# Two expert tiles begun ahead of the last two blocks' rows, and all ordered steps in a new order

## The chip, the cores and the metric

The kernel runs on one core of one Trainium2 chip. The metric is device time in microseconds (us). Before the change three timed runs gave 394.88, 397.08 and 398.47, a median of 397.08. All arithmetic is in float32.

## The reference

The input is x of 8 batches of 112 rows of 256 values (896 rows). Three layers follow one another, each as x = layernorm(x + layer(x)):

- attention with one head: scores of 112 x 112 for each batch.
- a cross and self attention block: 16 heads of 16 values against a context of 375 rows, then 16 heads against the rows themselves, then a GELU feed-forward of 256 to 1024 to 256; each of the three has a residual and a layernorm with gain and shift.
- a routed feed-forward of 8 experts. This is what the change touches:

```python
scores = feats @ centroids.T
expert = argmax(scores, axis=1)              # one of 8 experts for each of the 896 rows
alpha  = sigmoid(sum(feats * centroids[expert]))
h      = (x - mean) * rsqrt(var + eps) * gamma[expert] + beta[expert]
y      = x + relu(h @ W1[expert].T + b1[expert]) @ W2[expert].T + b2[expert]
out    = alpha * y + (1 - alpha) * x
```

The routing follows from the fixed inputs. Worked out with the reference, the rows of each expert are 77, 185, 60, 155, 126, 101, 115, 77. Of the first 640 rows (blocks 0 to 4), 52 go to expert 0 and 166 to expert 1.

## The kernel before, in words

**Two halves.** Everything up to the routing is a list of some 650 short steps with names such as `ct` or `f2`. The string `ORDER` writes their order out, and `steps()` numbers them. Each engine (TensorE as PE, VectorE as DVE, ScalarE as ACT, GpSimd as POOL) walks the same list in its own block and does its own part of every step; a step in which an engine has no part costs it nothing. So `ORDER` fixes the order of work on every in-order engine at once. Behind the list comes fixed code for the expert tiles. SP issues most loads from a queue of its own with waits written by hand.

**The step names that matter here.** Letters a, c and s are the first attention, the cross and the self attention. Then, by block of 128 rows (seven blocks, 0 to 6): `f1` and `f2` are the two layers of the GELU feed-forward (L729, L739), `zf`, `zb`, `zn` normalise a block (DVE L1062, L1002, L1071), `zx` transposes it (PE L538, DVE L1012), `sc` scores it against the centroids and picks the expert (PE L745, DVE L1078 to L1099), `rk` ranks each row within its expert and computes its slot (PE L753 and L754, DVE L1107 to L1115), `al` finishes alpha and lets POOL scatter the 128 rows to `x_slots` in HBM (L1466). `sb` 7 ends the last batch's self attention; POOL's two adds for it are L1480 and L1483. `wm` is four matmuls that compute nothing (L778), put where PE would stand idle. `tot` counts rows per expert (L768). PSUM outputs pass through a ring of two banks (`out_slot`) that DVE frees.

**Slots and tiles.** Each expert has 128 slots, tile t being expert t for t below 7. Rows ranked past 128 go into parts of 32 rows, and four parts make one mixed tile, which runs as tile 7 and always runs; further mixed tiles run only when more than four parts are used. A mixed tile's weights are fetched by POOL with gathers.

**Tile 0 is begun early.** When blocks 0 to 4 have been scattered, SP loads the first 128 slots (`xs_early`, L474). `en` (DVE L1126) normalises them, `ei` transposes them (PE L763) and applies gain and shift (ACT L1342, into `xsT`), and eight `first` steps do the first layer (PE L546, four instructions each). Blocks 5 and 6 (the last `LATE` = 2) are scattered only after that load. `room` makes this sound: it raises expert 0's count to 128 if it is below, so that later rows of expert 0 cannot take a slot of the loaded tile and go to a part instead. In the order before, the list ends with `wm en al rk ei tot first*8`.

**Behind the list** PE does `second_layer(0)` (L557), `tile_transposed(1)` (L566), and then, for t from 1 to 8, first layer of t, transpose of t + 1, second layer of t. DVE does `place_rest` (L1140 to L1156), `normalise_tile(1)` (L1187), `base_tile(0)` (L1205), and then gain, normalise, finish (L1250), add (L1239) and base steps in a fixed pattern, with `name_parts` (L1167 to L1176) after t = 0. SP loads tiles 1 to 8 (L485) once all seven scatters have landed.

**The weights of the experts** overwrite the weights of finished stages. SP loads experts 5 to 7 (L471, three loads of 2 MB) after `move_rows(7)`, which waits for POOL's second add of `sb` 7.

## Time and profile before

| | us |
|---|---|
| median of three runs | 397.08 |
| the three runs | 394.88, 397.08, 398.47 |
| time of the profiled execution | 395.12 |
| its span, from first to last instruction | 393.2 |
| PE busy in it | 378.5 |
| DVE busy | 261.6 |
| ACT busy | 241.2 |
| POOL busy | 126.8 |

The page is one profiled execution. Its first part gives busy time by engine; a busy PE is not a PE at its peak, since the ends of matmuls are modelled. The chain that ended last follows the work back from the last instruction: 92% of the span lies on PE in it. A view by stretches gives, for chosen stretches of the span, the busy time of each engine, TensorE's granted clock (1.00 is full), the mean share of the 16 DMA engines in use and what they moved. In the views in order of time each line is a start, a duration, an instruction, and in brackets the idle time ahead of it with what ended it.

### The profile page before, as it was taken

Reading aid. Unit: us, or ns where it says so; the run is one execution under the profiler, and the core shown is the slowest. Engines: PE = TensorE matmul, PEld = TensorE weight load, DVE = VectorE, ACT = ScalarE, POOL = GpSimd, SP = SyncE. Lnnn points to the kernel's source line nnn. Section 1 sums busy time; section 2 is a strip of 40 time slices with the busy share of each in tenths; the row PEclk is TensorE's granted clock in tenths of the full one; section 3 lists DMA queues with packets and bytes.
Section 4 is the critical chain, followed back from the end, with each engine's and each line's share of the span. In section 5 each row is a group of like instructions: output and inputs, shape, how many; then the busy total and the mean of one; then the engine's idle time right before and its main releaser. Section 6 shows DMA issues by size and latency. Waiting matters only on the chain.

```text
span 393.2 us, 10249 instructions
## 1 busy us (share of the span) xinstructions
PE 378.5 (96%) x3630; PEld 319.8 (81%) x3630; DVE 261.6 (67%) x906; ACT 241.2 (61%) x812; POOL 126.8 (32%) x250
## 2 busy tenths in 40 slices
PE   8999999989999999999999999999999889999992
PEld 8886887877888888879888888888889788999671
DVE  5478877857768777887776954457878866445331
ACT  1126776778889888988999989598332032332230
POOL 5152125212103141432310402351464446732231
PEclk9999999999999999999999999999999999999997
DMA  7943250351011101241000001990019743599100
GB/s 211 317 133 127 81 190 3 81 204 40 30 42 27 46 0 31 63 206 42 10 19 3 13 4 50 420 405 19 16 37 419 280 176 83 188 415 424 73 13 32
DMA packets 13989, 48.88 MB, mean 124 GB/s; under 512 B 2016, under 2 KB 8640, under 8 KB 11760
## 3 DMA queue, kind: packets, MB, share of 16 engines
q1 hardware_dynamic: 11968, 35.58, 26.1%
q0 software_dynamic: 1824, 12.35, 8.0%
q8 instruction: 31, 0.51, 0.5%
q10 hardware_dynamic: 144, 0.26, 0.2%
q14 instruction: 22, 0.18, 0.1%
HBM read 41.44 MB, written 4.91 MB: 118 GB/s over the span
## 4 chain that ended last, share of the span: by engine, by line
PE 92%; ACT 3%; DVE 2%; issue 1%; POOLq 0%; POOL 0%; DVEq 0%; ACTq 0%
PE bank_pt L693 14%; PE bank_out L531 12%; PE bank_scores L546 7%; PE bank_out L557 7%; PE bank_scores L677 7%; PE bank_out L715 7%; PE bank_out L739 6%; PE bank_out L517 5%; PE bank_out L524 5%; PE bank_pt L729 5%; PE bank_out L586 3%; PE bank_scores L683 2%; PE bank_out L538 2%; PE bank_out L628 1%; PE bank_pt L618 1%
## 5 line engine op out<-in xcount | busy, mean ns | idle before, releaser
L1297 ACT ACTIVATE arena<-arena,negmaxc 112x375 f32<-112x375 f32 x128 | 77.0, 606 | 11.5 <-DVE negmaxc L1046 11.0
L1046 DVE CUSTOM_DVE_ANT_0 arena<-bank_scores,arena 112x375 f32<-112x375 f32 x128 | 65.5, 540 | 19.8 <-PE bank_scores L683 11.0
L1317 ACT ACTIVATE arena<-bank_pt 125x448 f32<-125x448 f32 (+1 forms) x128 | 65.3, 544 | 17.7 <-PE bank_pt L693 17.2
L693 PE MATMUL bank_pt<-ident,arena 112*125 112x112 f32 (+1 forms) x512 | 70.4, 272 | 0.0
L693 PEld LDWEIGHTS bank_pt<-ident,arena 112*125 112x125 f32 (+1 forms) x512 | 63.1, 175 | 8.6 <-issue 1.6
L531 PE MATMUL bank_out<-arena 128*112 128x256 f32 (+1 forms) x224 | 57.0, 384 | 0.0
L1308 ACT ACTIVATE arena<-bank_scores,negmaxs 112x112 f32<-112x112 f32 x128 | 43.6, 357 | 3.2 <-DVE negmaxs L1052 1.6
L531 PEld LDWEIGHTS bank_out<-arena 128*112 128x112 f32 (+1 forms) x224 | 37.2, 181 | 7.1 <-issue 1.6
L1357 ACT ACTIVATE arena<-bank_scores,consts 128x128 f32<-128x128 f32 x64 | 18.3, 368 | 39.4 <-PE bank_scores L546 39.4
L1412 POOL TENSOR_TENSOR vareps<-meanvar,scal 112x1 f32<-112x1 f32 (+1 forms) x47 | 10.1, 215 | 87.8 <-DVE meanvar L911 75.6
L546 PEld LDWEIGHTS bank_scores<-arena 128*128 128x128 f32 x256 | 29.6, 192 | 2.0 <-issue 1.7
L546 PE MATMUL bank_scores<-arena 128*128 128x128 f32 x256 | 30.1, 276 | 1.1 <-DVE arena L1217 0.9
L715 PE MATMUL bank_out<-arena 125*32 125x112 f32 (+1 forms) x1024 | 28.3, 260 | 1.2 <-issue 1.2
L557 PE MATMUL bank_out<-arena 128*128 128x256 f32 x128 | 29.0, 379 | 0.0
L677 PE MATMUL bank_scores<-arena 32*112 32x375 f32 x256 | 28.8, 519 | 0.0
L715 PEld LDWEIGHTS bank_out<-arena 125*32 125x32 f32 (+1 forms) x1024 | 24.1, 109 | 4.5 <-issue 2.0
L1415 POOL TENSOR_TENSOR rstd<-vareps,scal 112x1 f32<-112x1 f32 (+1 forms) x47 | 26.3, 560 | 3.7
L729 PE MATMUL bank_pt<-arena 128*128 128x256 f32 (+1 forms) x128 | 27.4, 359 | 0.1
L1308 ACT ACTIVATION_READ_ACCUMULATOR arena<-bank_scores,negmaxs 112x1 f32 x128 | 26.6, 208 | 0.0
L739 PE MATMUL bank_out<-arena 128*128 128x256 f32 x112 | 25.8, 383 | 0.6 <-ACT arena L1336 0.4
L557 PEld LDWEIGHTS bank_out<-arena 128*128 128x128 f32 x128 | 23.7, 190 | 2.9
L1052 DVE TENSOR_REDUCE negmaxs<-bank_scores 112x4 f32<-112x448 f32 x32 | 19.6, 613 | 9.0 <-PE bank_scores L683 9.0
(191 smaller groups left out, 665.2 us busy)
## 6 DMA issues: line engine op xcount, KB each, us to landing
arena<-moe SPq DMA_DIRECT2D x8, 2048.0 KB, 13.4
arena<-ctxT SPq DMA_DIRECT2D x8, 375.0 KB, 3.6
arena<-mask SPq DMA_DIRECT2D x8, 164.1 KB, 3.4
x_slots<-arena SPq DMA_DIRECT2D x8, 130.0 KB, 2.7
arena<-x_slots SPq DMA_DIRECT2D x8, 130.0 KB, 2.2
arena<-weights SPq DMA_DIRECT2D x2, 512.0 KB, 6.4
arena<-rows SPq DMA_DIRECT2D x1, 1024.0 KB, 13.2
arena<-weights SPq DMA_DIRECT2D x1, 1024.0 KB, 5.0
```

The source lines that it names most:

```text
L531: last = mm(dst[0:rows, 0:D], src[:, k], w[:, k], start=k == 0, stop=k == C - 1)
L546: last = mm(bank[2 * (t % 2) + f // 4][:, f % 4 * 128:(f % 4 + 1) * 128], w1[:, c, f * 128:(f + 1) * 128], xsT[:, t % 2, c], start=c == 0, ...
L557: last = mm(bank[6 + t % 2][:, 0:D], hidT[:, t % 2, f], w2[:, f], start=f == 0, stop=f == FC - 1)
L677: last = mm(score_bank[j][0:S, 0:KX], qzC[at, u % 2, m, p], keysT[at, u % 2, m], start=True, stop=True)
L693: last = nc.tensor.transpose(dst[0:kp, j * S:(j + 1) * S], probs[0:S, (n % 2) * HG + j, c * kp:(c + 1) * kp], ident[0:S, 0:S])
L715: last = mm(dst[32 * j:32 * j + 32, at:at + S], v[:, c, cols:cols + 32], probsT[0:kp, (2 * h + p) % RT, c, j * S:(j + 1) * S], start=p == ...
L729: last = mm(dst[:, at * n:(at + 1) * n], fi_sb[:, k, f * 128:(f + 1) * 128], x3T[:, k, blocks[0] * BLOCK:blocks[0] * BLOCK + n], start=k = ...
L739: last = mm(dst[:, 0:D], hiddenT[:, f, at], fo_sb[:, f], start=f == 0, stop=f == FC - 1)
L1046: v.tensor_tensor_reduce(out=probsC[0:S, i % (2 * HG)], in0=score_bank[j][0:S, 0:KX], in1=masks[0:S, u % 2], scale=-1.0, scalar=3.0e38, op ...
L1297: a.activation(probsC[0:S, i % (2 * HG)], probsC[0:S, i % (2 * HG)], ACT.Exp, bias=negmax["c"][0:S, u, at:at + 1], scale=-1.0, accum_out=s ...
L1308: a.activation(probsS[0:S, (i % 2) * HG + j], score_bank[j][0:S, SELF_AT:SELF_AT + S], ACT.Exp, bias=negmax["s"][0:S, u, at:at + 1], accum ...
L1317: a.activation(probsT[0:kp, n % RT, c], pt_bank[PT[stage, i] % RP][0:kp, 0:HG * S], ACT.Copy).then_inc(pt_free, 1)
```

## The change

- `EARLY` = 2: tile 1 (expert 1) is treated as tile 0 is. SP loads it into `xs[:, 1]` right behind the load of tile 0, once `f2` 4 has been read. There are now two `en`, two `ei` and sixteen `first` steps in the list; `ei` 1 has ACT apply gain and shift for expert 1. `room` raises the counts of experts 0 and 1. The scatters of blocks 5 and 6 also wait for the load of tile 1.
- Behind the list PE does both second layers and then `tile_transposed(2)`. DVE does `place_rest`, `name_parts`, `base_tile(0)`, `add_tile(0)`, `base_tile(1)`, `normalise_tile(2)` and enters its loop at t = 1. Tiles 2 to 8 are loaded as before.
- `ORDER` is another order of the same steps, from its first line to its last. From step `sy` 7 on it reads (numbers added): sy7 rk1 zb3 al1 f1.10 rk2 sb7 zn2 sc3 f1.11 sx7 f2.4 zn3 zf4 al2 f2.5 zx4 al3 zb4 f1.12 rk3 sc4 zn4 zf5 f1.13 rk4 al4 zb5 zn5 f2.6 wm0 zx5 room wm1 zf6 wm2 zx6 sc5 zb6 wm3 en0 sc6 rk5 al5 wm4 ei0 rk6 first0 zn6 first1 al6 first2 tot ei1 first3 to first5 en1 first6 to first15. Before it read: sy7 sc3 f1.10 sb7 rk1 al1 rk2 f1.11 sx7 al2 zn3 f2.4 zf4 f2.5 zx4 al3 f1.12 zb4 rk3 sc4 zn4 f1.13 zf5 al4 rk4 zb5 zn5 f2.6 room zx5 wm0 wm1 zf6 sc5 zx6 zb6 wm2 al5 rk5 sc6 wm3 zn6 wm4 en0 al6 rk6 ei0 tot first0 to first7.

```diff
--- before.py
+++ after.py
@@ -59,24 +59,25 @@
 
 LAG = 8
 LATE = 2
+EARLY = 2
 WARM = 4
 WARM_FIRST = 6
 ORDER = (
...
-    "cv sx st ct cm pv qk st cm pr cm sm cm pv ct*2 cm cy qk st ct sb cm*2 cv ct st sm cm cb cm sy sn sv ct*2 cx cm qk cm cv ct cm cn "
-    "ct sm cm sqk pr cn sn st pv st ct qk ct pr sm sx sv ct sx ct sm qk f1 st sm qk pv st sb f1 sm cy qk sy cb f1 sx sn*2 f1 cx f2 st*2 "
-    "sqk zf pr f1 zx zb pr qk sm pv*2 sb f1 sy sv sm zn qk st sx sb sm f2 qk f1 sx zf f1 zx sc sn qk st sm sc f2 sn al rk st zf st zb "
-    "f2 pr*2 zb pv*2 zf f1 zx*2 zn*2 zb f1 sc sy sc f1 sb rk al rk f1 sx al zn f2 zf f2 zx al f1 zb rk sc zn f1 zf al rk zb zn f2 room "
-    "zx wm*2 zf sc zx zb wm al rk sc wm zn wm en al rk ei tot first*8 ")
...
+    "ct*2 cm pv cm qk st sx pr cm*2 sb pv st ct sm cm cy cv cb ct*2 sn qk ct cn ct cm sb cm sm sv cm cv ct st cm cx sy qk pr cm st cm*3 "
+    "sqk ct sm cn ct sn pv ct qk ct pr sm sv ct sx ct sx qk st sm f1 sb sx st sm qk pv st f1 sm cy qk sy f1 sn cb f1 cx sn f2 st pr sqk "
+    "st f1 zf pr zx sm qk pv zb pv f1 sb sx sy qk sm st sc sb f2 qk st sm sx f1 zf sv zx zn f1 rk sm sc zb qk st f2 sn*2 zf zn st f2 "
+    "pr*2 pv*2 zb f1 zf zx*2 al f1 sc sy rk zb al f1 rk sb zn sc f1 sx f2 zn zf al f2 zx al zb f1 rk sc zn zf f1 rk al zb zn f2 wm zx "
+    "room wm zf wm zx sc zb wm en sc rk al wm ei rk first zn first al first tot ei first*3 en first*10 ")
 
 
 def aqk_of(u):
@@ -96,7 +97,7 @@
             i = count.get(stage, 0)
             order.append((stage, i))
             count[stage] = i + (len(batches_of_aqk(i)) if stage == "aqk" else 1)
-    for early, later in ((("sc", BLOCKS - LATE - 1), ("room", 0)), (("room", 0), ("sc", BLOCKS - LATE)), (("en", 0), ("ei", 0)), (("ei", 0), ("first", 0)), (("rk", BLOCKS - 1), ("tot", 0)),
+    for early, later in ((("sc", BLOCKS - LATE - 1), ("room", 0)), (("room", 0), ("sc", BLOCKS - LATE)), (("en", 0), ("ei", 0)), (("ei", 0), ("first", 0)), (("f2", 4), ("en", 1)), (("ei", 1), ("first", FC)), (("rk", BLOCKS - 1), ("tot", 0)),
                          (("f1", FIRST_PIECE[-1] - 1), ("ei", 0)), (("sm", GROUPS - 1), ("ei", 0))):
         assert order.index(early) < order.index(later), (early, later)
     return order
@@ -232,6 +233,7 @@
         xsT = at_late(2 * C * 128, 0).rearrange("p (r c s) -> p r c s", r=2, c=C)
         hidT = at_late(2 * F, 512).rearrange("p (r f s) -> p r f s", r=2, f=FC)
         xs = at_late(4 * XW, 2560).rearrange("p (r d) -> p r d", r=4)
+        early_x, early_xn = [xs_early, xs[:, 1]], [xsn_early, at_late(D, 2048)]
         xsn = at_late(2 * D, 3600).rearrange("p (r d) -> p r d", r=2)
         yrow = at_late(2 * D, 4112).rearrange("p (r d) -> p r d", r=2)
         ys = at_late(2 * D, 4624).rearrange("p (r d) -> p r d", r=2)
@@ -274,7 +276,7 @@
         minus_centroids = sb("minus_centroids", [128, E])
         onehot = sb("onehot", [128, B, E])
         chosen = sb("chosen", [128, B, E])
-        room = sb("room", [1, 1])
+        room = sb("room", [1, EARLY])
         ranked_for = sb("ranked_for", [128, E])
         rank = sb("rank", [128, B])
         ebase = sb("ebase", [128, B])
@@ -472,6 +474,8 @@
             sp.wait_ge(scattered, 16 * (BLOCKS - LATE))
             sp.wait_ge(hidden_ready, EARLY_PIECES)
             sp.dma_start(xs_early, x_slots[0:128, :]).then_inc(early_in, 16)
+            sp.wait_ge(out_free, OUT["f2", 4] + 1)
+            sp.dma_start(xs[:, 1], tile_rows(1)).then_inc(tile_in[1], 16)
             sp.wait_ge(out_full, OUT["f2", BLOCKS - 1] + 1)
             sp.dma_start(b2_sb.rearrange("p e d -> p (e d)"), b2rows.to_broadcast([128, E * D])).then_inc(moe_b2_in, 16)
             sp.wait_ge(out_free, N_OUT)
@@ -484,7 +488,7 @@
                     sp.wait_ge(t_stats, t - 3)
                 sp.dma_start(xs[:, t % 4], tile_rows(t)).then_inc(tile_in[t % 4], 16)
 
-            for t in range(1, E + 1):
+            for t in range(EARLY, E + 1):
                 load_tile(t)
             used = parts_used(sp)
             with ExitStack() as further:
@@ -755,22 +759,26 @@
 
                 elif stage == "room":
                     pe.wait_ge(counted, 1)
-                    mm(out_slot(slot)[0:1, 0:1], chosen[:, BLOCKS - LATE - 1, 0:1], ones[:, 0:1], start=True, stop=True).then_inc(out_full, 1)
+                    mm(out_slot(slot)[0:1, 0:EARLY], ones[:, 0:1], chosen[:, BLOCKS - LATE - 1, 0:EARLY], start=True, stop=True).then_inc(out_full, 1)
                 elif stage == "ei":
-                    pe.wait_ge(early_normed, 1)
-                    pe.wait_ge(probs_ready, PROBS["sm", GROUPS - 1] + HG)
+                    pe.wait_ge(early_normed, i + 1)
+                    if i == 0:
+                        pe.wait_ge(probs_ready, PROBS["sm", GROUPS - 1] + HG)
+                    else:
+                        pe.wait_ge(t_xT_ready, i)
                     for c in range(C):
-                        last = nc.tensor.transpose(bank[2 + c][:, 0:128], xsn_early[:, c * 128:(c + 1) * 128], ident[:, :])
+                        last = nc.tensor.transpose(bank[2 + c][:, 0:128], early_xn[i][:, c * 128:(c + 1) * 128], ident[:, :])
                     last.then_inc(t_xT_full, 1)
                 elif stage == "tot":
                     pe.wait_ge(hidden_ready, FIRST_PIECE[-1])
                     pe.wait_ge(placed, BLOCKS)
                     mm(total_of, ones[:, :], chosen[:, BLOCKS - 1], start=True, stop=True).then_inc(totals, 1)
                 elif stage == "first":
-                    if i == 0:
-                        pe.wait_ge(moe_in[0], 16)
-                        pe.wait_ge(t_xT_ready, 1)
-                    first_layer(0, (i,))
+                    t, f = divmod(i, FC)
+                    if f == 0:
+                        pe.wait_ge(moe_in[t], 16)
+                        pe.wait_ge(t_xT_ready, EARLY if t else 1)
+                    first_layer(t, (f,))
                 elif stage == "wm":
                     if i == 0:
                         pe.wait_ge(probs_ready, PROBS["sm", GROUPS - 1] + HG)
@@ -779,8 +787,9 @@
 
             pe.wait_ge(out_free, N_OUT)
 
-            second_layer(0)
-            tile_transposed(1)
+            for t in range(EARLY):
+                second_layer(t)
+            tile_transposed(EARLY)
             used = None
 
             def hidden_of_rows(t, half):
@@ -832,7 +841,7 @@
                             last = mm(bank[6 + t % 2][at, 0:D], hidT[:, t % 2, f, at], w2[:, k, f], start=f == 0, stop=f == FC - 1)
                     last.then_inc(t_y_full, 1)
 
-            for t in range(1, E + 1):
+            for t in range(EARLY, E + 1):
                 if t == 5:
                     used = parts_used(pe)
                 open_tile(t)
@@ -1115,15 +1124,16 @@
                     v.tensor_scalar(token_slot[:, i:i + 1], slotf[:, i:i + 1], spare[:, 0, i:i + 1], None, ALU.min).then_inc(placed, 1)
                 elif stage == "room":
 
-                    v.tensor_scalar(room[0:1], full(slot)[0:1, 0:1], -1.0, 128.0, ALU.mult, ALU.add).then_inc(out_free, 1)
+                    v.tensor_scalar(room[0:1], full(slot)[0:1, 0:EARLY], -1.0, 128.0, ALU.mult, ALU.add).then_inc(out_free, 1)
                     dve.wait_ge(out_free, slot + 1)
                     dve.wait_ge(counted, 1)
-                    counts = chosen[0:1, BLOCKS - LATE - 1, 0:1]
+                    counts = chosen[0:1, BLOCKS - LATE - 1, 0:EARLY]
                     link(v.scalar_tensor_tensor(counts, room[0:1], 0.0, counts, ALU.max, ALU.add))
                 elif stage == "en":
 
-                    dve.wait_ge(early_in, 16)
-                    v.tensor_scalar(xsn_early, xs_early[:, 0:D], xs_early[:, MEAN:MEAN + 1], xs_early[:, RSTD:RSTD + 1],
+                    dve.wait_ge(tile_in[1] if i else early_in, 16)
+                    x = early_x[i]
+                    v.tensor_scalar(early_xn[i], x[:, 0:D], x[:, MEAN:MEAN + 1], x[:, RSTD:RSTD + 1],
                                     ALU.subtract, ALU.mult).then_inc(early_normed, 1)
             dve.wait_ge(out_free, N_OUT)
 
@@ -1250,19 +1260,22 @@
                 v.tensor_scalar(ys[:, j % 2], yrow[:, j % 2], meanvar[:, j % NR, 0:1], rstd[:, j % NR], ALU.subtract, ALU.mult)\
                     .then_inc(t_y_ready, 1)
 
-            v.tensor_copy(tile_token[:, 0:1], xs_early[:, TOKEN:TOKEN + 1]).then_inc(t_normed, 1)
+            for t in range(EARLY):
+                v.tensor_copy(tile_token[:, t:t + 1], early_x[t][:, TOKEN:TOKEN + 1]).then_inc(t_normed, 1)
             place_rest()
-            normalise_tile(1)
-            base_tile(0)
+            name_parts()
+            for t in range(EARLY - 1):
+                base_tile(t)
+                add_tile(t)
+            base_tile(EARLY - 1)
+            normalise_tile(EARLY)
             used = None
-            for t in range(E + 2):
+            for t in range(EARLY - 1, E + 2):
                 for j, step in ((t, rows_tile), (t + 1, gain_tile), (t + 2, normalise_tile), (t - 1, finish_tile), (t, add_tile), (t + 1, base_tile)):
                     if t == 5 and step == add_tile:
                         used = parts_used(dve)
                     if 0 <= j <= E and not (step == rows_tile and mixed(j) is None):
                         step(j)
-                if t == 0:
-                    name_parts()
 
             with ExitStack() as further:
                 for t in range(E + 1, TILES):
@@ -1337,9 +1350,10 @@
                     last.then_inc(hidden_ready, 1)
                 elif stage == "ei":
 
-                    act.wait_ge(t_xT_full, 1)
+                    act.wait_ge(t_xT_full, i + 1)
                     for c in range(C):
-                        last = a.activation(xsT[:, 0, c], bank[2 + c][:, 0:128], ACT.Identity, bias=col("beta", c), scale=col("gamma", c))
+                        last = a.activation(xsT[:, i, c], bank[2 + c][:, 0:128], ACT.Identity,
+                                            bias=col("beta", i * C + c), scale=col("gamma", i * C + c))
                     last.then_inc(t_xT_ready, 1)
                 elif stage == "al":
                     act.wait_ge(best_scaled, i + 1)
@@ -1463,6 +1477,7 @@
                     pool.wait_ge(placed, i + 1)
                     if i >= BLOCKS - LATE:
                         pool.wait_ge(early_in, 16)
+                        pool.wait_ge(tile_in[1], 16)
                     g.indirect_dma_start(out=x_slots, out_offset=bass.IndirectOffsetOnAxis(ap=token_slot[:, i:i + 1], axis=0),
                                          in_=xrows[:, i], in_offset=None, bounds_check=(E + B) * 128 - 1).then_inc(scattered, 16)
                 elif stage in ("cb", "sb"):
```

## Rows read from the trace of the kernel before

**Rows 1.** Page, part 1: busy time, share of span, instructions by engine.
```profile
PE 378.5 (96%) x3630; PEld 319.8 (81%) x3630; DVE 261.6 (67%) x906; ACT 241.2 (61%) x812; POOL 126.8 (32%) x250
```

**Rows 2.** Busy time by engine of three stretches, with granted clock, DMA share, GB/s.
```profile
core 0: us, PE busy (x) PEld busy (x) DVE busy (x) ACT busy (x) POOL busy (x), PEclk, DMA share, GB/s
20.00:300.00 280.00, 278.15 (x2911) 231.34 (x2910) 203.65 (x704) 215.21 (x725) 80.98 (x167) 1.00 0.25 89
386.00:388.00 2.00, 0.00 (x0) 0.00 (x0) 1.01 (x3) 0.00 (x0) 0.75 (x2) 1.00 0.04 8
388.00:390.00 2.00, 0.00 (x0) 0.00 (x0) 0.41 (x1) 0.00 (x0) 0.74 (x1) 0.58 0.02 4
```

**Rows 3.** PE lines 20 to 300: busy, mean ns, idle before and its releaser.
```profile
L715 PE MATMUL bank_out<-arena 125*32 125x112 f32 (+1 forms) x1024 | 28.3, 260 | 1.2 <-issue 1.2
```

**Rows 4.** Chain that ended last: start us, duration us, what; PE stretches only.
```profile
307.39 0.13 PE bank_out L758 x2
...
308.56 1.79 PE bank_scores L778 x16
...
317.75 3.81 PE bank_scores L546 x32
321.56 3.46 PE bank_out L557 x16
325.02 0.23 PE bank_pt L566 x2
...
326.15 3.81 PE bank_scores L546 x32
...
333.63 3.57 PE bank_scores L546 x32
```

**Rows 5.** PE in order of time: start, duration, line, tiles, idle before and releaser.
```profile
316.33 0.44 PE L763 MATMUL bank_scores<-ident,arena 128*128 128x128 f32 x2 [0.53 <-DVE arena L1126]
317.25 0.36 PE L768 MATMUL bank_pt<-chosen,ones 128*128 128x8 f32 x2 [0.49 <-DVE token_slot L1115]
```

**Rows 6.** DVE in order of time, same columns; steps sb, rk, zb, sc, zn, en.
```profile
289.86 0.40 DVE L1002 TENSOR_SCALAR arena<-arena,meanvar,rstd 112x256 f32<-112x256 f32 x1
...
312.75 0.40 DVE L1002 TENSOR_SCALAR xrows<-arena,meanvar,rstd 128x256 f32<-128x256 f32 x1
...
313.13 0.15 DVE L1107 CUSTOM_DVE_ANT_0 ranked_for<-bank_out,onehot 128x8 f32<-128x8 f32 x1
...
313.90 0.21 DVE L1078 SCALAR_TENSOR_TENSOR gap<-minus_centroids,meanvar,bank_out 128x8 f32<-128x8 f32 x1
...
315.34 0.42 DVE L1071 BATCH_NORM_STATS2 stats<-xrows 128x6 f32<-128x256 f32 x1
...
315.89 0.38 DVE L1126 TENSOR_SCALAR arena<-arena 128x256 f32<-128x256 f32 x1
...
316.89 0.21 DVE L1115 TENSOR_SCALAR token_slot<-slotf,spare 128x1 uint32<-128x1 f32 x1
```

**Rows 7.** SP's queue in order of time: the issues of three loads.
```profile
292.54 1.57 SPq L471 DMA_DIRECT2D arena<-moe  x3
312.72 0.33 SPq L474 DMA_DIRECT2D arena<-x_slots  x1
...
321.03 14.22 SPq L485 DMA_DIRECT2D arena<-x_slots  x5
```

**Rows 8.** Line 474 alone: time from issue to landing.
```profile
DMA to landing us min/median/max: 2.1/2.1/2.1
```

**Rows 9.** POOL in order of time: sb's adds and the scatters of blocks 1, 4 and 6.
```profile
290.34 0.72 POOL L1480 TENSOR_TENSOR arena<-arena 112x256 f32<-112x256 f32 x1 [0.93 <-DVE arena L1002]
...
292.26 1.09 POOL L1466 DMA_INDIRECT x_slots<-xrows,token_slot  x1 [0.39 <-DVE token_slot L1115]
...
307.12 1.05 POOL L1466 DMA_INDIRECT x_slots<-xrows,token_slot  x1 [0.80 <-issue]
...
318.40 1.05 POOL L1466 DMA_INDIRECT x_slots<-xrows,token_slot  x1 [0.80 <-POOL xrows L1455]
```

20 rows, old and new, of the table ORDER are left out of this document.

## The prediction

> **What bounds the kernel.** I read the busy times first, then the stretches, then the chain. PE is busy 378.5 us of 393.2, far ahead of DVE at 67% and ACT at 61% [rows 1]. From 20 to 300 us it is busy 278.15 of 280 [rows 2]. So the new order has 1.85 us to win there, and 1.20 of that is one gap that ended with "issue", in the middle of the 1024 small matmuls of L715 and behind no semaphore [rows 3]. After the last matmul of the last tile PE has nothing to do until the end. What is left is the seam between the list and the tiles. The chain shows it: the `room` matmul behind `f2` 6 starts at 307.39, and the first layer of tile 2 starts at 333.63 [rows 4]. These 26.24 us hold the same PE work before and after the change: `zx` 5 and 6, `sc` and `rk` of the two last blocks, five `wm` steps, two early or ordinary transposes, sixteen first-layer steps, two second layers, one more transpose. By the chain's durations that is about 21.3 us (two first layers of 3.57 at the full rate, two second layers of 3.46, five `wm` of 1.79 / 2 = 0.90, the rest 2.8), so about 4.9 us is waiting, besides the 4.5 of `wm` that compute nothing. The question is where the waits go.
>
> **The new seam, step by step.** I keep the clock of the trace, with `f2` 6 ending at 307.39.
>
> DVE up to `zb` 6: the order swaps `sc` 5 and the copy of `zx` 6, the same instructions, so `zb` 6 starts at 312.75 as now [rows 6] and ends near 313.15. Next in DVE's queue is now `en` 0, ahead of `sc` 6, `rk` 5 and `rk` 6. In the old order it stood behind them and started at 315.89 [rows 6]. But it needs the rows of tile 0. SP issued that load at 312.72 [rows 7], when the scatter of block 4 had landed, and it took 2.1 us [rows 8]: 314.82. Nothing in the change makes that scatter earlier: it is issued when `rk` 4 is done, behind the same DVE and POOL work. So DVE, free at 313.15, stands still for 1.7 us, and `sc` 6, `rk` 5, `rk` 6, `zn` 6 and `en` 1 stand behind it in its queue. That wait is what takes the place of the old one.
>
> From there: `en` 0 starts at 314.85. From the start of `en` to the start of `ei` on PE is 316.33 - 315.89 = 0.44, and from `ei` to the first `first` 317.75 - 316.33 = 1.42 [rows 4 to 6], so `first` 0 could start at 316.71, 1.04 earlier than now. DVE goes on at about 315.15: `sc` 6 takes 315.34 - 313.90 = 1.44, `rk` 313.90 - 313.13 = 0.77 each, `zn` 315.89 - 315.34 = 0.55, two `al` 0.06 each [rows 6]. So `sc` 6 ends at 316.59, `rk` 5 and its `al` at 317.42, `rk` 6 at 318.19, `zn` 6 and `al` at 318.80. There `en` 1 starts; its rows were loaded right behind tile 0's.
>
> PE: `first` 0 to 2 (0.446 each, a first layer of 3.57 over eight) run to 318.05. `tot` needs the slots of block 6: 317.25 - 316.89 = 0.36 after the start of that instruction [rows 5, 6], 318.42. `ei` 1 needs `en` 1: 318.80 + 0.44 = 319.24. Thirteen `first` follow, from 319.46 to 325.26; ACT has prepared tile 1 by 319.24 + 1.42 = 320.66, before `first` 8. Two second layers: 332.18. The transpose of tile 2 and the wait for its gain cost 326.15 - 325.02 = 1.13 [rows 4], as they did for tile 1. The first layer of tile 2 starts at 333.31, against 333.63: a gain of 0.3.
>
> What could be late behind that is not. `place_rest` and `name_parts` on DVE end before the second layer of tile 0 at 328.7, and tile 2 is loaded in its shadow. POOL's gathers for the mixed tile start about 1 us later, since `finish_tile(0)` now comes behind the gain of tile 2; their cover is the tiles up to the mixed one, some 30 us. From tile 2 on nothing changes.
>
> **The rest of the order.** Up to the seam I bound the effect by -1.85 (every gap gone) and +3 (new gaps of the size of the seam's own waits, about 0.5 each [rows 5], at six places); I take 0, because DVE and ACT are busy 73% and 77% of that stretch [rows 2], as much cover as now. One piece reaches the seam. `sb` 7 now stands behind `rk` 1, `al` 1 and `rk` 2. For DVE that replaces `sc` 3 (1.44) by 0.77 + 0.33 (`zb` 3, which also came before it) + 0.06 + 0.77, half a us later than 289.86. For POOL the scatter of block 1, which started at 292.26 behind the two adds, now comes ahead of them [rows 9]. So the three 2 MB loads, issued at 292.54 [rows 7], start 0.5 to 0.8 later. They matter, for they delay the scatter of block 4: issued at 307.12, landed at 312.72, 5.6 us; the scatter of block 6, with no such traffic, took 321.03 - 318.40 = 2.6 [rows 7, 9]. The 3.0 us above that are their share, and what shifts them shifts `en` 0. I take +0.5, with 0 and +3 as ends: `al` 2 has also moved behind `zf` 4, into the middle of the three loads, and its 128 rows may still be in the queue when block 4's come.
>
> **Sum:** -0.3 + 0.5 + 0 = +0.2 against the profiled execution's 395.12. The median of the timed runs is 2.0 higher, at 397.08; the difference applied to it gives 397.3. I take 397.2.
>
> **The rule on queues.** The row shows a small scatter that takes 5.6 us under the loads and 2.6 without [rows 7, 9]. The Trainium skill, in "DMA: Bandwidth & Descriptors", section "Queues, rings and completion order", says that each DMA engine takes turns between the queues it has work for, packet by packet. By that alone a small scatter would hardly suffer behind three large loads, and the sum would lose its wait for tile 0; the row speaks for the longer time.
>
> **Rivals.**
>
> The rows are in time. If block 4's scatter lands as the undisturbed one does, the load lands by 312 and `en` 0 runs at 313.15: everything behind it is 1.7 earlier. With the 0.3 that is -2.0, and with the gaps of the long stretch closed -3.9: 393.2 to 395.1. For: two of the old delay's causes, the moment of the large loads and of `al` 1, have moved. Against: the loads start later, not earlier. Chance 0.22.
>
> The rows are late, and the clock falls. This is the one on the slower side. Each us that tile 0's rows land behind 314.82 costs one, since DVE's whole queue, and through it PE's, hangs on `en` 0. With the ends above that is up to +3. In my forecast PE stands idle from about 313.5, the end of `wm` 4, for 1.8 us; the trace shows that after its last work PE's granted clock is still 1.00 from 386 to 388 and a mean of 0.58 from 388 to 390 [rows 2] on the way to the lower level (1.2 GHz). If late rows lengthen the idle time, the first layers could start at that level: eight steps of 0.446 at twice the time are +3.6. So from +1 to +7, 398 to 404; it passes 1% from about 318.8 for the landing, or sooner with the clock. Chance 0.14. The Trainium skill's page "TensorE: Matmul & The Clock Gate", Part 1, says that the throttled clock is the default and that activity releases it; by that rule idle time at the seam costs more than itself, and the gaps of under 1 us that this trace has there left the clock at full.
>
> The new order opens gaps in the long stretch: +1 to +5, 398.3 to 402. For: all steps moved at once. Against: the distances by PE work between producer and consumer (scores to transposes, transposes to the value product) are like the old ones, and the cross attention's first scores stand earlier in the list. Chance 0.10.
>
> More work than meant. If `room` left more than four parts in use, another mixed tile would run, at least a first and a second layer, 7 us, behind weights gathered late. With the routing of these inputs it can't: expert 1 has 166 rows in the first 640, so `room` does nothing to it, and the parts are 1 (expert 0, 128 + 25 rows), 2 and 1: four, as before. Chance 0.02, which covers a mistake of mine.
>
> The order closes gaps that the trace hides, in matmuls that count as busy: below 393. Chance 0.04.
>
> **Numbers.** The forecast, 395.5 to 398.5, has 0.48. The old runs spread from 394.88 to 398.47, so 1% (4 us) is about what can be told from no change. Faster by over 1%: the 0.04 and a third of the first rival, 0.12. Slower by over 1%: half of the second, a third of the third, the extra tile, 0.12. Within: 0.76. The range, 393.2 to 400.8, leaves out the far ends of both.
>
> **What would show it.** Right: DVE shows a wait of 1.5 to 2 us ahead of the first L1126 instruction, released by the load of L474; PE a gap of 1 to 2 us ahead of the first early transpose and another ahead of the second; the time from the end of `f2` 6 to the third first layer is 26 to 27 us; L471 is issued 0.5 to 0.8 later against `f2` 6. Wrong: no wait ahead of `en` 0, or PE idle of more than 2.5 us between 20 and 300, or a granted clock below 1.00 near the seam. A fifth part in use would show as a second run of the mixed tile's matmuls.

## The result, and the profile after

The changed kernel takes 395.36 us in the median of 20 runs (393.81 to 397.17); the kernel before took 397.70 in 20 runs beside it (394.88 to 398.97). The ratio is 0.9957, with a 95% interval of 0.9939 to 0.9976: a gain of 0.4%, small, but beyond the measurement's uncertainty. I had forecast 397.2, no change at all. The time is inside my range, and the direction was missed.

The profiled execution took 394.46 (span 392.5) against 395.12 (393.2). Two places moved, in opposite directions, and the view that shows both is PE in order of time. Of the kernel after, around the seam (start, duration, line, tiles, idle before and what ended it):

```profile
301.02 3.70 PE L743 MATMUL bank_out<-arena 128*128 128x256 f32 x16
...
310.35 1.14 PE L786 MATMUL bank_scores<-ident 128*128 128x128 f32 x8
313.29 0.44 PE L770 MATMUL bank_scores<-ident,arena 128*128 128x128 f32 x2 [1.80 <-DVE arena L1136]
314.34 0.39 PE L757 MATMUL bank_out<-chosen,ones 128*128 128x8 f32 x2 [0.61 <-DVE onehot L1096]
...
317.24 0.69 PE L770 MATMUL bank_scores<-ident,arena 128*128 128x128 f32 x2
317.72 6.55 PE L550 MATMUL bank_scores<-arena 128*128 128x128 f32 x52
324.11 7.07 PE L561 MATMUL bank_out<-arena 128*128 128x256 f32 x32
331.42 0.44 PE L570 MATMUL bank_pt<-ident,arena 128*128 128x128 f32 x2 [0.24 <-DVE arena L1197]
332.74 3.81 PE L550 MATMUL bank_scores<-arena 128*128 128x128 f32 x32 [0.87 <-issue]
```

The first row is `f2` 6, the last is the first layer of tile 2. Before, `f2` 6 started at 303.69, so the long stretch ahead of it is 2.67 us shorter. The same view of before puts the first layer of tile 2 at 333.47 (the chain in [rows 4] has 333.63). So the seam, from `f2` 6 to there, took 29.78 before and takes 31.72: 1.94 longer. From there to the end it is 59.7 and 59.8. These three terms give -0.7, the difference of the spans. The two rows of before:

```profile
303.69 3.70 PE L739 MATMUL bank_out<-arena 128*128 128x256 f32 x16
...
333.47 3.73 PE L546 MATMUL bank_scores<-arena 128*128 128x128 f32 x32
```

The busy times and the long stretch, answering to [rows 1 to 3]. First the page's part 1, then the stretch from 20 to 300 us, then the line of the small matmuls, which was L715 and is L719:

```profile
PE 378.7 (96%) x3630; PEld 320.2 (82%) x3630; DVE 262.1 (67%) x904; ACT 242.2 (62%) x814; POOL 127.1 (32%) x250
```
```profile
20.00:300.00 280.00, 279.38 (x2933) 233.14 (x2932) 207.26 (x716) 216.27 (x727) 81.56 (x168) 1.00 0.26 92
```
```profile
L719 PE MATMUL bank_out<-arena 125*32 125x112 f32 (+1 forms) x1024 | 27.9, 260 | 0.0
```

PE does 1.23 us more in the same 280, and the gap of 1.20 that [rows 3] showed with "issue" behind it is gone.

In the seam the row to look at is `en` 0 on DVE, which [rows 6] had at 315.89 without a wait; and the chain, which gives the reason (start, duration, what):

```profile
312.82 0.41 DVE L1136 TENSOR_SCALAR arena<-arena 128x256 f32<-128x256 f32 x1 [2.28 <-DMA arena<-x_slots]
```
```profile
304.42 6.33 DMA x_slots<-xrows,token_slot
310.77 2.03 DMA arena<-x_slots
```

The scatter of block 4 took 6.33 us (5.60 before), the load of tile 0 behind it 2.03, and DVE stood 2.28. Then comes what I had only as a rival. TensorE's granted clock, in stretches of 1 us (columns as in [rows 2]):

```profile
315.00:316.00 1.00, 1.00 (x8) 1.00 (x8) 0.90 (x7) 0.00 (x0) 0.00 (x0) 0.76 0.78 328
316.00:317.00 1.00, 1.00 (x8) 1.00 (x6) 0.93 (x6) 0.00 (x0) 0.62 (x1) 0.50 0.04 16
317.00:318.00 1.00, 1.00 (x7) 0.97 (x6) 0.93 (x5) 0.03 (x1) 0.89 (x3) 0.50 0.06 16
318.00:319.00 1.00, 1.00 (x7) 1.00 (x7) 0.83 (x6) 0.95 (x3) 0.31 (x1) 0.53 0.39 133
```

From about 315.5 to 319 the clock is at its lower level, 1.2 GHz. A first-layer step takes 0.85 there instead of 0.446 (its start to the next one's), and about 3.4 us at half rate cost 1.6 to 1.7. In before's profile the clock is 1.00 from 312 to 321:

```profile
312.00:321.00 9.00, 7.47 (x61) 7.05 (x62) 7.58 (x45) 2.36 (x8) 2.87 (x4) 1.00 0.45 163
```

### The profile page after: what moved, and what is told of

Same layout as the page of the kernel before. It is cut to its first block, busy times and chain, and to the rows that moved or that the text cites. A ratio compares the mean times of both kernels' runs of the same rounds, so it can differ in the third digit from the quotient of the medians.

```text
span 392.5 us, 10250 instructions
## 1 busy us (share of the span) xinstructions
PE 378.7 (96%) x3630; PEld 320.2 (82%) x3630; DVE 262.1 (67%) x904; ACT 242.2 (62%) x814; POOL 127.1 (32%) x250
## 4 chain that ended last, share of the span: by engine, by line
PE 81%; DVE 5%; ACT 4%; DMA 3%; issue 3%; another core or an unknown queue 1%; POOL 1%; POOLq 0%; SPq 0%; DVEq 0%; ACTq 0%
PE bank_pt L697 15%; PE bank_out L535 12%; PE bank_scores L681 7%; PE bank_out L719 6%; PE bank_scores L550 6%; PE bank_out L521 5%; PE bank_out L561 5%; PE bank_out L528 5%; PE bank_pt L733 4%; PE bank_out L590 3%; PE bank_out L743 3%; PE bank_scores L687 2%; DMA x_slots<-xrows,token_slot 2%; ACT arena L1321 1%
## 5 line engine op out<-in xcount | busy, mean ns | idle before, releaser
L550 PE MATMUL bank_scores<-arena 128*128 128x128 f32 x256 | 31.4, 283 | 0.9 <-issue 0.9
L550 PEld LDWEIGHTS bank_scores<-arena 128*128 128x128 f32 x256 | 30.8, 199 | 1.7 <-issue 1.5
L719 PE MATMUL bank_out<-arena 125*32 125x112 f32 (+1 forms) x1024 | 27.9, 260 | 0.0
L719 PEld LDWEIGHTS bank_out<-arena 125*32 125x32 f32 (+1 forms) x1024 | 24.0, 109 | 2.5 <-DVE arena L1021 0.5
L1310 ACT ACTIVATION_READ_ACCUMULATOR arena<-arena,negmaxc 112x1 f32 x128 | 24.8, 194 | 0.0
```

Of the source, the lines that this page charges most:

```text
L550: last = mm(bank[2 * (t % 2) + f // 4][:, f % 4 * 128:(f % 4 + 1) * 128], w1[:, c, f * 128:(f + 1) * 128], xsT[:, t % 2, c], start=c == 0, ...
L719: last = mm(dst[32 * j:32 * j + 32, at:at + S], v[:, c, cols:cols + 32], probsT[0:kp, (2 * h + p) % RT, c, j * S:(j + 1) * S], start=p == ...
L1310: a.activation(probsC[0:S, i % (2 * HG)], probsC[0:S, i % (2 * HG)], ACT.Exp, bias=negmax["c"][0:S, u, at:at + 1], scale=-1.0, accum_out=s ...
```

## The experiments

Eleven runs followed, ten of changed kernels and one (e9) of the kernel after again, each beside runs of the kernel before on the same chip. Ratios are to those runs, whose medians were 396.21 us beside e1 to e4, 396.00 beside e5, e8, e9 and e10, and 396.35 beside e11 to e13; the first two rows are the measurement above. "Order" is the list up to `f2` 6, "seam" is everything behind it, and "loads" are the three 2 MB loads of the weights of experts 5 to 7. The last three figures of a profile are its start of `f2` 6, the time from there to the first layer of tile 2, and the rest of the span.

| kernel | order | seam | loads | median | ratio, 95% interval | profile |
|---|---|---|---|---|---|---|
| before | old | old | at once | 397.70 | 1 | 303.69 + 29.78 + 59.7 |
| after | new | new | at once | 395.36 | 0.9957, 0.9939 to 0.9976 | 301.02 + 31.72 + 59.8 |
| e9 (after again) | new | new | at once | 394.72 | 0.9960, 0.9941 to 0.9980 | 301.33 + 31.70 + 59.8 |
| e1 | new | old | at once | 395.28 | 0.9979, 0.9964 to 0.9994 | 301.99 + 32.11 + 59.7 |
| e2 | old | new | at once | 396.42 | 0.9992, 0.9959 to 1.0025 | 304.54 + 29.33 + 59.7 |
| e10 | old, FFN weights later | old | at once | 395.50 | 0.9980, 0.9959 to 1.0000 | 302.83 + 30.43 + 59.7 |
| e3 | new | new, filled | at once | 395.19 | 0.9976, 0.9959 to 0.9993 | 301.46 + 32.24 + 59.8 |
| e5 | new | `en` 0 later | at once | 395.57 | 0.9980, 0.9959 to 1.0001 | 301.99 + 32.11 + 59.8 |
| e4 | new | new | all behind tile 3 | 398.68 | 1.0064, 1.0043 to 1.0086 | 301.78 + 28.28 + 66.6 |
| e12 | old | old | spread | 396.64 | 0.9997, 0.9968 to 1.0025 | 303.81 + 30.55 + 59.7 |
| e13 | old | new | spread | 395.58 | 0.9968, 0.9938 to 0.9998 | 304.29 + 28.44 + 61.8 |
| e8 | new | new | spread | 393.12 | 0.9922, 0.9896 to 0.9948 | 301.28 + 28.28 + 61.7 |
| e11 | new | new | spread, sooner | 391.66 | 0.9866, 0.9820 to 0.9913 | 301.53 + 28.43 + 59.7 |

**e1 and e2: the two halves of the change.** e1 is the kernel before with the new list up to `f2` 6 and its own tail; e2 is the changed kernel with the old list up to there.

```
e1:  ORDER = <new, up to the last f2> + <old: "room zx wm*2 zf sc ... en al rk ei tot first*8">
e2:  ORDER = <old, up to the last f2> + <new: "wm zx room wm ... ei first*3 en first*10">
```

> The kernel before, with the new order up to f2 6 and the old order behind it (one early tile). Theory A (the gain comes from the long stretch, the seam takes part of it back): the changed trace reaches f2 6 at 301.02 against 303.69, 2.7 us sooner, and here the old seam keeps all of it: 2.3 to 3 us below the kernel before (ratio 0.992 to 0.994), below the changed kernel by 0 to 1. Theory B (the second early tile gains, the order is neutral, and the 2.7 us are chance of one execution): ratio 0.998 to 1.002.

> The changed kernel (two early tiles, new seam), with the old order up to f2 6. Theory A: the seam alone costs what it cost between the two traces, 31.72 - 29.94 = 1.8 us from the start of f2 6 to the third first layer: ratio 1.003 to 1.006. Theory B: it keeps the whole gain, ratio 0.995 to 0.997.

e1 came out between its two theories, and e2 reached neither. With the new list `f2` 6 starts at 301.0 to 302.0 in all eight profiles that have it, and with the old one at 303.7 to 304.5 (302.83 in e10). So the gain ahead of the seam is real and belongs to the order. The seam by itself is worth nothing that can be measured with the loads where they are. But e1's gain in time, 0.2% or 0.8 us, is less than the 1.7 to 2.6 of its first term. In its profile the seam is 2.33 us longer than in before. About 1.6 of that is the clock, which falls here too, although e1 has the waits of the old seam: the first layer of tile 0 takes 5.28 us to the start of what follows, where before takes 3.65. The other 0.7 is a wait for ACT ahead of the second layer of tile 1. The old tail has it in e1, e10 and e12 (0.37 to 0.48 us of idle time, and 0.6 to 0.8 later to tile 2's first layer) and not in before's profile; why is open. The clock of e1, then that wait:

```profile
316.00:317.00 1.00, 0.94 (x7) 0.97 (x8) 0.90 (x4) 0.00 (x0) 0.76 (x2) 0.87 0.49 178
317.00:318.00 1.00, 1.00 (x7) 1.00 (x6) 0.83 (x6) 0.00 (x0) 0.36 (x1) 0.50 0.08 21
```
```profile
330.54 3.72 PE L557 MATMUL bank_out<-arena 128*128 128x256 f32 x16 [0.42 <-ACT arena L1357]
```

e2 shows one more cost of the new list. With the old list, loads and `f2` 6 are 11.15 us apart (293.39 and 304.54), block 4's scatter takes 5.04 and PE waits 0.49 ahead of `ei` 0. With the new one they are 9.81 apart (291.21 and 301.02), the scatter takes 6.33 and PE waits 1.80. So a part of what the order gains ahead of `f2` 6 it gives back at the seam.

**e10: what the gap at 83 us waits for.** In e2 the "issue" gap comes back with the old list (1.73 us, at 85.37), and so it does in e12 and e13. It stands behind the two 1 MB loads of the FFN weights, which SP issued in before at 76.73 and 77.36. e10 is the kernel before with these loads one block later.

```
-                if u == 3:
+                if u == 4:
                     sp.dma_start(fi_sb, fi).then_inc(w_ffn, 16)
                     sp.dma_start(fo_sb, fo).then_inc(w_ffn, 16)
```

> The kernel before with the two 1 MB loads of the FFN weights issued one block later (u == 4 instead of u == 3), nothing else changed. Theory (in the old order PE's next instructions are fetched right behind these two loads and come 1.2 to 1.7 us late, which is the gap with nothing but issue ahead of it at 83 to 85 us): that gap is gone, f2 6 starts 1 to 1.7 us sooner than in before (303.7), ratio 0.995 to 0.998, unless the loads meet another fetch one block later, where a gap of the same kind would stand instead. Rival (the gap belongs to the old order of steps or to matmul records): the gap stays at 83 to 85 us and the time is that of before, 0.999 to 1.001.

Before, 78 to 86 us in two stretches (second number PE's busy time, last two the DMA share and GB/s):

```profile
78.00:82.00 4.00, 4.00 (x69) 3.56 (x69) 3.40 (x13) 4.00 (x17) 1.45 (x3) 1.00 1.00 352
82.00:86.00 4.00, 2.80 (x77) 2.03 (x65) 0.66 (x3) 2.02 (x10) 0.29 (x1) 1.00 0.48 195
```

and in e10:

```profile
78.00:82.00 4.00, 4.00 (x53) 3.26 (x49) 3.58 (x15) 4.00 (x15) 1.72 (x4) 1.00 0.21 64
82.00:86.00 4.00, 4.00 (x113) 3.47 (x102) 1.02 (x5) 2.96 (x15) 0.29 (x1) 1.00 0.01 4
```

In before the gap is this row, and e10 has none like it:

```profile
84.56 0.39 PE L715 MATMUL bank_out<-arena 125*32 125x112 f32 x5 [1.20 <-issue]
```

The gap is gone and none has opened at the loads' new place: the loads cause it. How is less certain. The DMA records hold 16 KB packets of kind "instruction". In before one begins at 82.14 and the previous one at 61.57; in e10, without the loads, the same one begins at 78.75. In the new order one passes at 77.23, only 1.5 us behind the first of the two loads, and the next is due at 84.12, when they are nearly through. That PE ran out of code because its fetch was held up behind the loads fits all of it, but the packets don't name an engine, so that link is argued. Of e10's gain of 1.55 us at that step, 0.86 is seen at `f2` 6; the first 10 us of that execution were slower by 0.7, which I put down to chance. Its seam then has the wait for ACT and is 0.65 longer than before's. In time the gain is 0.2%, with an interval that touches 1.

**e3 and e5: the wait for tile 0's rows filled, or moved.** e3 puts two `wm` steps ahead of `ei` 0. e5 puts `en` 0 behind `sc` 6 and `rk` 5, so that DVE does not stand, and also moves `en` 1 from behind `first` 5 to right behind `rk` 6, ahead of `zn` 6.

```
after: wm en sc rk al wm    ei rk first
e3:    wm en sc rk al wm wm*2 ei rk first
e5:    wm sc rk al en wm    ei rk en first
```

> The changed kernel with two more wm steps (eight more matmuls that compute nothing) in the gap ahead of the first ei. Theory C (the clock fell because PE stood idle there; the changed trace shows 0.50 from 316 to 318): the granted clock stays 1.00 through the seam and 1.2 to 1.6 us come back against the changed kernel, ratio to before 0.991 to 0.993. Rival (the clock falls anyway, or the first steps are slow for another reason): same time as the changed kernel, 0.995 to 0.997, or up to 0.3 us slower for the fill.

> The changed kernel with one step moved: en 0, which waits for the rows of tile 0, stands behind sc 6 and rk 5 instead of ahead of them (and ei 0 behind rk 5's). Theory (DVE's wait of 2.3 us at en 0 delays all that stands behind it): the wait at en 0 is under 0.5 us, en 0 starts at about the same time, but sc 6, rk 5 and rk 6 are done 1.5 to 2 us sooner; first 0 is not sooner, ei 1 is. Then 0 to 1.5 us under the changed kernel (0.992 to 0.997 to before). Rival (PE has first 0 to 2 to fill that stretch, and what counts is when tile 0's rows come): same time as the changed kernel within 0.3 us.

e3 shortened the idle time ahead of `ei` 0 from 1.80 to 0.88, and the clock fell all the same (0.53 to 0.50 from 317 to 320): the rival's outcome. The fill did not make the rows come sooner, and in that execution they came later (DVE waited 3.15 us ahead of `en` 0). In e5 DVE's wait is gone, as meant, and stands on PE instead:

```profile
314.16 0.44 PE L770 MATMUL bank_scores<-ident,arena 128*128 128x128 f32 x2 [1.69 <-DVE arena L1136]
```

`rk` 6 is behind it there, and DVE waits 1.17 us for it. The time is no better than that of e9 (395.57 against 394.72 on the same chip). But e5 is not a clean test of the place of `en` 0, since its clock was low from 314.5 to 321.3, twice as long as in after:

```profile
315.00:321.00 6.00, 5.65 (x28) 5.58 (x28) 3.69 (x21) 2.22 (x9) 2.85 (x4) 0.50 0.39 147
```

What such a move is worth at the full clock is not shown. What is left to move is the moment at which the rows come.

**e4, e8, e11: the loads moved away from the scatter.** All three take the 2 MB loads out of their place ahead of the wait for the scatters, and issue them behind tile loads.

```
-            for e in range(5, E):
-                sp.dma_start(moe_w[:, e], moe[e]).then_inc(moe_in[e], 16)
 ...
             for t in range(EARLY, E + 1):
                 load_tile(t)
+                if t == 3:                 # e4: all three
+                    for e in range(5, E): sp.dma_start(moe_w[:, e], moe[e])...
+                if 3 <= t <= 5:            # e8: expert t + 2
+                    sp.dma_start(moe_w[:, t + 2], moe[t + 2])...
+                if 3 <= t <= 4:            # e11: expert t + 3; expert 5 right behind tile 1's rows
+                    sp.dma_start(moe_w[:, t + 3], moe[t + 3])...
```

> The changed kernel with the three 2 MB loads of experts 5 to 7 issued behind the load of tile 3 instead of behind move_rows(7). Theory D (they hold up block 4's scatter, 6.35 us from issue to landing in the changed trace): the scatter lands in about 2.6 us, the early load 3.7 us sooner, en 0 waits under 0.3 us, the clock stays up, and tile 2 begins 3 to 4 us sooner: ratio to before 0.986 to 0.989. Rival (the scatter is slow of itself or by its own queue): landing 5 us or more, ratio 0.995 to 0.997. Third: the gain is given back because the loads now delay tile 2's rows or the mixed tile's weights: a wait of over 1 us behind the seam.

> The changed kernel with the 2 MB loads of experts 5, 6 and 7 issued one behind each of the loads of tiles 3, 4 and 5, so that the scatter of block 4 meets none of them and no small load waits behind more than one. Theory (the seam loses 2 us because that scatter lands after 6.3 us instead of 2.6 and the clock falls in the wait): scatter lands within 3.5 us, en 0 has no wait, first 0 starts about 12 us after f2 6 as in the run with all three loads moved, no wait of DVE above 2 us at tile 4, time 2 us under the changed kernel: 392.8 to 394, ratio to before 0.988 to 0.993. Rival (the tile loads behind any large load are late): DVE waits 3 us or more for tile 4 or 5, ratio 0.997 or above. Second rival (the clock falls for another reason): early part sooner, but 0.5 clock in 300:330 all the same, ratio 0.993 to 0.996.

> The changed kernel with expert 5's weights loaded right behind tile 1's rows (about 308 us), expert 6's behind tile 3, expert 7's behind tile 4. In the spread kernel the loads ran into POOL's gathers for the mixed tile (DMA share 1.0 from 330 to 365 us), which landed 20.7 us after issue and cost gaps of 1.08 and 0.55 us ahead of the last first layer and the mixed tile. Theory: DMA is free of the loads by 333 us, both gaps are under 0.2 us, the time is 0.5 to 1.5 us below the spread kernel: ratio 0.987 to 0.992. Rival (expert 5's load meets the scatters of blocks 5 and 6 and the load of the second-layer biases, and tile 2 or the bias comes late): a wait of 1 us or more between 318 and 333, ratio 0.992 or above.

In each of them block 4's scatter lands early. In e8 it is issued at 304.69, and the load behind it at 307.23: 2.54 us, against 6.33. SP in e8:

```profile
307.23 0.34 SPq L474 DMA_DIRECT2D arena<-x_slots  x1
```

PE's seam in e8:

```profile
301.29 3.70 PE L743 MATMUL bank_out<-arena 128*128 128x256 f32 x16
...
311.59 0.38 PE L770 MATMUL bank_scores<-ident,arena 128*128 128x128 f32 x2
312.23 0.39 PE L757 MATMUL bank_out<-chosen,ones 128*128 128x8 f32 x2 [0.26 <-DVE onehot L1096]
...
315.13 0.44 PE L770 MATMUL bank_scores<-ident,arena 128*128 128x128 f32 x2 [0.46 <-DVE arena L1136]
...
329.56 3.81 PE L550 MATMUL bank_scores<-arena 128*128 128x128 f32 x32 [1.06 <-issue]
```

The wait ahead of `ei` 0 is gone, the clock stays at 1.00 (300 to 330 us), and the seam takes 28.28: 3.4 less than in after. In e4 that gain was lost again, and more: the clock was at its lower level there too (0.50 from 344 to 350), and the rows of tile 4 were issued on the same SP queue behind 6 MB and took 18.0 us to land. DVE, and PE behind it:

```profile
344.67 0.41 DVE L1198 TENSOR_SCALAR arena<-arena 128x256 f32<-128x256 f32 x1 [9.81 <-DMA arena<-x_slots]
```
```profile
345.14 0.69 PE L571 MATMUL bank_pt<-ident,arena 128*128 128x128 f32 x2 [4.02 <-DVE arena L1198]
```

In e8 PE waited for no tile's rows, but the loads ran beside POOL's gathers for the mixed tile and its scatters of `out`, and two gaps opened behind:

```profile
359.86 3.81 PE L550 MATMUL bank_scores<-arena 128*128 128x128 f32 x32 [1.08 <-issue]
...
367.89 3.64 PE L822 MATMUL bank_scores<-arena 128*32 128x512 f32 x32 [0.55 <-DMA arena<-moe,part_row]
```

The second waits for the gathered weights. The first is put down to "issue", but DVE's timeline has the gain of that tile ending just ahead of it (359.04 + 0.72), and DVE had stood for a scatter of `out`:

```profile
357.27 0.41 DVE L1260 TENSOR_SCALAR arena<-arena,meanvar,rstd 128x256 f32<-128x256 f32 x1 [5.24 <-DMA out<-arena,tile_token]
```

They are most of the 2.0 by which e8's last term, 61.7, is above the 59.7 of before. e11 begins the loads at 308, and both gaps are gone. Its stretch from 333 to 365 has no idle time on PE, where e8's had 1.08:

```profile
333.00:365.00 32.00, 32.00 (x220) 30.09 (x220) 13.46 (x41) 10.51 (x37) 14.29 (x19) 1.00 0.93 380
```

e11 beats both kernels: 391.66 us, 1.3% below before.

**e12 and e13: is it only the loads?** The kernel before, and the changed kernel with the old list up to `f2` 6, each with e8's loads.

> The kernel before, with only the 2 MB loads of experts 5, 6 and 7 moved behind the loads of tiles 3, 4 and 5. Theory (block 4's scatter no longer meets them, so tile 0's rows are in 3 us sooner, but in the old seam en 0 stands behind sc 6 and rk 6 on DVE, which end at 315.9 against rows at 314.8): the seam gains at most 1 to 1.5 us, ratio 0.995 to 0.999. Rival (the whole 1.9 us of the spread kernel comes from the loads, whatever the seam): ratio 0.992 to 0.995, as low as the changed kernel with the same loads.

> The changed kernel with the old order up to f2 6, and the loads of experts 5 to 7 spread as above: the new seam with its rows in time. Theory (two tiles ahead of the last rows are worth about 2 us once tile 0's rows are in time, and nothing while they are late, as the seam alone showed with 0.999): from f2 6 to the first layer of tile 2 28 to 28.7 us against 29.9 before, ratio 0.993 to 0.996, and 1 to 1.5 us below the kernel before with the same loads. Rival (the seam is worth nothing either way): same as the kernel before with spread loads within 0.3 us.

The loads by themselves are worth nothing (0.9997). In e12 the rows come sooner, but `en` 0 stands behind `sc` 6 and `rk` 6 on DVE, and PE waits 0.54 ahead of `ei` as before. With the rows in time the new seam takes 28.44 in e13 against 30.55 in e12, 2.1 us less. About 0.8 of that is the wait for ACT, which e12 has and before has not; against the 29.78 of before it is 1.3. In time e13 is 1.1 us below e12; e13 has the gaps at the gathers (61.8), which e12 has not (59.7). So the new seam, with its early second tile, does what it is there for, once the rows are there.

**The clock over many runs.** Each run has a mean granted clock. It was 0.994 or more in 42 of 81 runs of the kernel before, in 0 of 20 runs of after, 0 of 12 of e9, 0 of 12 of e5, 1 of 12 of e1, 3 of 12 of e2 and 5 of 12 of e3; but in 9 of 12 of e13, 6 of 6 of e8 and 4 of 6 of e11. e10 has 6 of 12 and e12 5 of 12, as before; e4, with its wait at tile 4, 0 of 6. (Where in a run it fell is seen in the profiled ones alone.) The price can be read inside one kernel: after's 11 runs at 0.987 to 0.993 have a median of 394.72, and its 9 runs below that one of 396.02. (e5's profile, with the long stretch of low clock, has 0.986; after's has 0.989.) So a lower clock is the rule where the new seam has late rows, and rarer where its rows are in time. Idle time at the seam is not the whole reason: e1 has the waits of the old seam and the low clock in 11 of 12 runs, where before has it in about half. What else decides stays open.

## Why the prediction was wrong

**"I take 0" for the rest of the order** is the step that failed. The stretch ahead of `f2` 6 became 2.67 us shorter (2.4 in e9), beyond even my lower bound of -1.85. Two errors are in it. First, I argued from DVE's and ACT's cover, as if every gap there were a wait for data; but the largest one had "issue" behind it and no semaphore, as I had written myself. It was a wait that the FFN loads cause (e10), and a new order moves PE's place in the list against the moment of those loads. Second, the bound counted idle time alone. Set step against step, the old list loses 1.55 us at that one step (`pv` 3), where the view shows a gap of 1.20; the rest lies in matmuls that count as busy. The rival with 0.04, hidden gaps in busy matmuls, had that much truth. The size of the gain in e1's time, 0.2%, is less than the 0.4 to 0.7% that the profiles' first term would give; its profile has the clock (1.6 us) and the wait for ACT (0.7) for the rest.

**The wait on DVE** was right in kind: 1.7 us predicted ahead of `en` 0, 2.28 measured, with the term of +0.5 for the later loads at +0.7 (tile 0's load is issued 9.75 us behind the start of `f2` 6, it was 9.03). The loads themselves are 1.34 later against `f2` 6, where I had 0.5 to 0.8. The gap ahead of the first early transpose is 1.80 (I had 1 to 2). The second one that I expected, ahead of `ei` 1, is not there: PE was late itself by then, at half rate.

**The seam's sum** was +0.2 and, from the same start and end as there (29.94 before), is +1.8. Of the missing 1.6, 0.27 is gone by the first `first`, 13.79 behind the start of `f2` 6 where my working had 13.52. From there to the first layer of tile 2 I had 16.60; it is 17.93. e2 and e13, with the clock at full in their profiles, take 16.84 and 16.75 for that, so the clock's net share is 1.1 to 1.2. It lost 1.6 to 1.7 and gave back the 0.46 that PE waits ahead of `ei` 1 in those two. From the end of `f2` 6 to the third first layer it is 28.0 us, above the 26 to 27 that I had named as a sign of being right, and a clock below 1.00 near the seam was one of my signs of being wrong.

I had the clock in the rival of the slower side, with 0.14, and asked of it that the rows be later than I thought. It came with waits of 1.80 and 0.61, and even with e1's and e3's shorter ones. I had leaned on the old trace, where like gaps left the clock at full; but that was one execution, and about half of that kernel's runs have a lower mean clock. The Trainium skill, "TensorE: Matmul & The Clock Gate", Part 1, holds that the slow level is the default; after's profile agrees that idle time at the seam can cost more than itself (1.6 to 1.7 us for the clock behind waits of 1.80 and 0.61), while before's, e10's and e12's keep the clock at 1.00 through gaps of about 0.5 each.

**The rival "rows in time"** was the best piece of the working, as the counterfactual. It said that everything behind `en` 0 comes 1.7 sooner, a seam of -2.0 against before. e13's is 1.3 shorter than the 29.78 of before, and e8's is 1.5 shorter: the way is right, and the size a third to a half too large. It did not come true in the change itself, whose new order issues the loads later against `f2` 6, as my point against it had said. The Trainium skill, "DMA: Bandwidth & Descriptors", section "Queues, rings and completion order", has each DMA engine take turns between its queues packet by packet. I had set against it the row by which a small scatter suffers under large loads all the same, and that stands: it took 6.33 us under the loads and 2.54 without them in kernels alike but for the loads.

**The two errors cancelled in part.** A gain of 2.67 that I hadn't and a loss of 1.9 where I had 0.2 give -0.7 in the profiles, against my +0.2. That the time fell inside my range is luck. The medians differ by more (2.3); before's profiled execution, at 395.12, is faster than all but one of its 20 runs. No fifth part ran, no gap opened in the long stretch, and POOL's gathers were covered, as I had said.

## What to carry to other kernels

Early work at a seam is worth what its input's arrival lets it be: before it is put ahead in an engine's queue, find the large transfers that its small one runs among, and move those, one at a time and into idle DMA time (together with the change, 0.4% became 1.3%). A gap whose end is "issue" need not be a wait for data: look at what the DMA engines carried in the microseconds ahead of it (the gap at 84 us), and at what the engine that feeds it had just ended (the gap at 359 us in e8, which did wait for DVE). Bound the effect of a new order by comparing step with step, and from several executions, not by the idle time of one.

## What the runs showed of the hardware

- Behind two 1 MB loads PE stood for 0.9 to 1.7 us with "issue" as the only releaser, in four profiles of the old list (before, e2, e12, e13), and no longer once they were moved by a block (e10).
- A 130 KB load issued behind 6 MB on the same queue landed after 18.0 us (e4), against 2.1 without large loads (e8). A scatter on POOL's queue under the same 6 MB landed after 6.33 (5.04 in e2, 6.79 in e9), against 2.54 in e8.
- TensorE's clock fell to 1.2 GHz for about 3.4 us behind gaps of 0.5 us each in e1 and stayed at 2.4 GHz with gaps of the same size in before's and e10's profiles. The mean clock of one kernel varies by execution, 0.985 to 0.993 in after, and 1.3 us goes with it.
